# A graph layer on eight cores: another operand and another count for TensorE's spare products, and new sequences of calls on four engines

### What is the reference?

```python
h = jnp.maximum(_layernorm(x), 0.0)
x = x + gat(h, adj, W, a)          # per graph: 256 nodes, 128 features
h = jnp.maximum(_layernorm(x), 0.0)
x = x + gnn(h, adj, ...)

def gat(h, adj, W, a):
    h = h @ W
    e = leaky_relu(h @ (a1 + a2))[:, :, None]      # one score per row
    att = softmax(where(adj > 0, e, NEG), axis=2)
    return elu(att @ h)

def gnn(x, mask, ...):
    h = relu(bn1(conv1(x.T)))                      # 1 tap
    x_conv = relu(bn2(conv2(h)) + x.T)             # 17 taps, 128 x 128 each
    s = x @ w_se.T + b_se                          # 3 coordinates
    A = exp(-squared_distances(s)) * mask
    x_nmp = A @ relu(x @ w_msg.T + b_msg)
    return gru(input=concat([x_conv, x_nmp]), hidden=x)
```

### What was edited?

Two things. First, the spare products of `spare` take a column of ones, spread over 128 columns, for both operands, and the warm-up waits for the ones (set by VectorE) and no longer for the identity (made by GpSimd, which now clears pads before it); 17 of them stand ahead of `attention_weights` where there were 9. `late_spare` is as before. Second, the calls of TensorE, ScalarE and VectorE come in new sequences; the diff shows the first part of each, and the later parts (the interleaving of convolution, gates and aggregation) are permuted in the same way, with the same calls.

```diff
 # GpSimd
+            pads()
             constants()
-            pads()
             clear_rows()
 # TensorE
             def spare(n):
+                one = ones_raw[:, 0:1].to_broadcast([128, 128])
                 for _ in range(n):
-                    pe.matmul(P_hT[0][:, 0:128], ident[:, :], ident[:, :], start=True, stop=True)
+                    pe.matmul(P_hT[0][:, 0:128], one, one, start=True, stop=True)
...
             def warm_up(n):
-                pe.wait_ge(ident_ready, 1)
+                pe.wait_ge(ones_ready, 1)
                 spare(n)
...
-            warm_up(5)
+            warm_up(6)
+            spare(1)
+            spare(1)
+            spare(1)
+            spare(1)
+            spare(1)
+            spare(1)
+            spare(1)
             spare(1)
             spare(1)
             spare(1)
             spare(1)
             attention_weights()
-            spare(1)
-            spare(1)
             degrees(0)
+            neighbours(0)
             spare(1)
             spare(1)
             degrees(1)
-            neighbours(0)
             neighbours(1)
             tap_sum(0)
             project(0)
             project(1)
+            spare(1)
             tap_sum(1)
+            spare(1)
+            spare(1)
             tap_sum(2)
             tap_sum(3)
             late_spare(1)
+            degrees(2)
+            degrees(3)
             tap_sum(4)
-            spare(1)
             tap_sum(5)
-            degrees(2)
-            spare(1)
-            degrees(3)
-            spare(1)
             tap_sum(6)
             tap_sum(7)
+            spare(1)
+            spare(1)
+            spare(1)
+            spare(1)
+            spare(1)
             late_spare(1)
-            spare(1)
-            spare(1)
             spare(1)
             spare(1)
             spare(1)
             neighbours(2)
...
 # ScalarE
             table()
+            front(0)
             attention_weights()
             front(1)
-            front(0)
-            weights(0)
             sums_out(0)
             sums_out(1)
+            weights(0)
             far_part(0)
             far_part(1)
             elu(0)
+            hh_weights()
             elu(1)
             conv2_high(0)
-            hh_weights()
             front(2)
...
 # VectorE
             mask(0)
+            scores(0)
             mask(1)
             scores(1)
-            scores(0)
             leaky(0)
+            leads(0)
             kinds(0)
-            leads(0)
             logits(0)
+            statistics(2, x_sb, st0)
             row_shares(0)
-            statistics(2, x_sb, st0)
+            moments(2, st0, mv0)
+            variance(1, mv0, var0, var0_ready)
+            mask(2)
             attended(0)
-            moments(2, st0, mv0)
+            mask(3)
             attended(1)
-            variance(1, mv0, var0, var0_ready)
             grown(0)
-            mask(2)
             grown(1)
-            mask(3)
             residual(0)
...
```

More of the change, by code:

```diff
@@ L736, in _ @@
             late_spare(1)
+            degrees(2)
+            degrees(3)
             tap_sum(4)
-            spare(1)
             tap_sum(5)
-            degrees(2)
-            spare(1)
-            degrees(3)
-            spare(1)
             tap_sum(6)
             tap_sum(7)
-            late_spare(1)
             spare(1)
             spare(1)
+            spare(1)
+            spare(1)
+            spare(1)
+            late_spare(1)
             spare(1)
@@ L758, in _ @@
             messages(0)
+            messages(1)
             residual(0)
-            messages(1)
             common_high(0, 0, 1)
@@ L770, in _ @@
             common_low(0, 0, 1)
+            hidden(0, 0)
             common_low(0, 1, 2)
@@ L774, in _ @@
             common_low(0, 4, 5)
-            hidden(0, 0)
+            common_low(0, 5, 6)
+            common_low(0, 6, 7)
+            common_low(0, 7, 8)
+            common_low(0, 8, 9)
             conv2_parts(0, 9, 10)
             conv2_parts(0, 10, 11)
-            common_low(0, 5, 6)
             conv2_parts(0, 11, 12)
-            common_low(0, 6, 7)
             conv2_parts(0, 12, 13)
+            hidden(0, 2)
             conv2_parts(0, 13, 14)
             conv2_parts(0, 14, 15)
-            common_low(0, 7, 8)
             conv2_parts(0, 15, 16)
-            common_low(0, 8, 9)
             conv2_parts(0, 16, 17)
             conv2_parts(0, 17, 18)
+            features(0)
             conv2_parts(0, 18, 19)
@@ L791, in _ @@
             conv2_parts(0, 20, 21)
-            features(0)
+            hidden_state(2)
             conv2_parts(0, 21, 22)
             conv2_parts(0, 22, 23)
+            distances(0)
             conv2_parts(0, 23, 24)
[L796 to L799, removed]
             conv2_parts(0, 24, 25)
+            conv2_parts(0, 25, 26)
             messages(2)
@@ L803, in _ @@
             hidden(0, 1)
+            conv1(2)
+            aggregate(0)
+            aggregate(1)
             common_high(1, 0, 1)
             common_high(1, 1, 2)
+            features(1)
             common_high(1, 2, 3)
-            conv2_parts(0, 25, 26)
             common_high(1, 3, 4)
-            aggregate(0)
-            aggregate(1)
             common_high(1, 4, 5)
-            features(1)
             common_high(1, 5, 6)
             common_high(1, 6, 7)
+            nmp_gate(0, 0)
+            conv_gate_high(0, 0)
+            distances(1)
+            conv_gate_low(0, 0)
+            conv_gate_high(1, 0)
+            conv_gate_low(1, 0)
+            nmp_gate(0, 2)
             common_high(1, 7, 8)
             common_high(1, 8, 9)
+            conv_gate_high(0, 2)
+            conv_gate_low(0, 2)
+            conv_gate_high(1, 2)
+            conv_gate_low(1, 2)
             common_low(1, 0, 1)
+            nmp_gate(0, 1)
+            conv_gate_high(0, 1)
+            conv_gate_low(0, 1)
+            conv_gate_high(1, 1)
             common_low(1, 1, 2)
[L819 to L823, removed]
+            conv_gate_low(1, 1)
+            conv2_parts(1, 9, 10)
+            aggregate(2)
             common_low(1, 2, 3)
             common_low(1, 3, 4)
[L826 to L829, removed]
+            aggregate(3)
+            conv2_parts(1, 10, 11)
             common_low(1, 4, 5)
-            conv_gate_low(0, 1)
-            conv_gate_high(1, 1)
             common_low(1, 5, 6)
[L834 to L843, removed]
             conv2_parts(1, 11, 12)
-            residual(1)
-            aggregate(2)
-            aggregate(3)
             conv2_parts(1, 12, 13)
@@ L851, in _ @@
             conv2_parts(1, 15, 16)
+            common_low(1, 6, 7)
+            common_low(1, 7, 8)
+            common_low(1, 8, 9)
             conv2_parts(1, 16, 17)
@@ L855, in _ @@
             conv2_parts(1, 19, 20)
+            residual(1)
             conv2_parts(1, 20, 21)
@@ L870, in _ @@
             conv_gate_high(2, 2)
-            conv_gate_low(2, 2)
             nmp_candidate(3)
             conv_gate_high(3, 2)
+            conv_gate_low(2, 2)
+            conv_gate_low(3, 2)
             hidden_update(2)
-            conv_gate_low(3, 2)
             nmp_update(2)
@@ L1068, in _ @@
             conv2_high(2)
+            ih_weights()
             conv2_high(3)
             conv2_high(4)
-            ih_weights()
+            conv2_high(5)
             sums_out(2)
-            conv2_high(5)
             weights(1)
@@ L1085, in _ @@
             residual(0)
+            conv2_common(0)
             message(0)
-            conv2_common(0)
+            new_hidden(0)
             normalise(2, x1, rstd1, shift1, shift1_ready, n1, n1_ready[2])
@@ L1092, in _ @@
             affinity(1)
-            conv1_out(1)
+            hidden_high(2)
             affinity_high(0)
             affinity_high(1)
-            new_hidden(0)
-            hidden_high(2)
             message(1)
+            conv1_out(1)
             conv2_out(0)
             aggregated(0)
+            conv2_out(1)
             feature_rows(1)
-            conv2_out(1)
             diff_high(1)
@@ L1106, in _ @@
             reset_gate(0)
+            reset_gate(1)
             affinity_high(2)
             affinity_high(3)
+            new_state(0)
             update_gate(0)
-            reset_gate(1)
+            new_state(1)
+            update_gate(1)
+            aggregated(1)
             conv2_common(1)
-            update_gate(1)
-            new_state(0)
-            new_state(1)
             residual(1)
-            aggregated(1)
             conv2_out(2)
@@ L1122, in _ @@
             new_state(2)
+            new_state(3)
             update_gate(2)
-            new_state(3)
             update_gate(3)
@@ L1434, in _ @@
             statistics1(1)
+            conv2_low(0)
+            moments(1, st1, mv1)
+            kinds(1)
             moments(0, st1, mv1)
-            kinds(1)
-            moments(1, st1, mv1)
```

(37 more changed lines are left out.)

### Where does the old version spend its time?

The page is one execution under the profiler, slowest core; times in us unless marked ns, Lnnn a source line. Parts: engine busy times, 40 slices in busy tenths (PEclk is TensorE's granted clock), DMA queues, the critical chain, the costliest instruction groups (busy, mean ns, idle before and its releaser), DMA issues.

```text
span 73.7 us, 1742 instructions; the slowest of 8 cores (70.6 to 73.7 us)
## 1 busy us (share of the span) xinstructions
PE 65.0 (88%) x449; PEld 60.1 (82%) x449; DVE 49.6 (67%) x185; ACT 41.6 (56%) x95; POOL 16.6 (23%) x38
## 2 busy tenths in 40 slices
PE   0990899999996899999999999999999999999900
PEld 0990898799995679998999679997999999899800
DVE  1070274619994969999993078999998990446680
ACT  0610451257529998980359989799698600164720
POOL 4945865001979040000650000000000000000000
PEclk9999755599999999999999999999999999999998
DMA  0799989940001507600000000000000022000012
GB/s 0 205 159 268 292 245 343 310 143 0 0 9 20 87 4 93 120 0 13 0 4 0 0 0 0 0 0 9 0 0 0 0 84 71 0 0 0 0 43 103
DMA packets 3034, 4.85 MB, mean 66 GB/s; under 512 B 336, under 2 KB 1872, under 8 KB 3024
## 3 DMA queue, kind: packets, MB, share of 16 engines
q1 hardware_dynamic: 2016, 3.08, 13.8%
q0 software_dynamic: 576, 1.18, 8.2%
q10 hardware_dynamic: 432, 0.47, 2.9%
HBM read 4.21 MB, written 0.52 MB: 64 GB/s over the span
## 4 chain that ended last, share of the span: by engine, by line
PE 70%; DMA 8%; DVE 5%; POOL 4%; issue 4%; ACT 3%; ACTq 1%; DVEq 0%; POOLq 0%
PE bank L442 9%; PE bank L444 9%; PE bank L443 9%; DMA att_sb<-att 8%; PE bank L502 6%; POOL rstd L414 4%; PE bank L599 3%; PE bank L608 3%; PE bank L600 3%; PE bank L522 3%; PE bank L544 3%; PE bank L449 3%; PE bank L556 2%; PE bank L702 2%; PE bank L711 2%
## 5 line engine op out<-in xcount | busy, mean ns | idle before, releaser
L442 PE MATMUL bank<-diffH,w2H 128*128 128x256 f32 x34 | 10.2, 300 | 0.0
L449 PE MATMUL bank<-ident 128*128 128x128 f32 x42 | 8.4, 354 | 2.0 <-POOL ident L359 2.0
L414 POOL TENSOR_TENSOR rstd<-var,minus_half 128x4 f32<-128x4 f32 x4 | 6.2, 1540 | 15.6 <-DVE var L1164 15.6
L443 PE MATMUL bank<-diffH,w2L 128*128 128x256 f32 x34 | 9.6, 282 | 0.0
L444 PE MATMUL bank<-diffL,w2H 128*128 128x256 f32 x34 | 9.6, 282 | 0.0
L449 PEld LDWEIGHTS bank<-ident 128*128 128x128 f32 x42 | 7.3, 257 | 1.9 <-issue 1.9
L442 PEld LDWEIGHTS bank<-diffH,w2H 128*128 128x128 f32 x34 | 6.4, 189 | 0.5 <-issue 0.5
L502 PE MATMUL bank<-maskT,h 128*128 128x258 f32 x16 | 6.0, 527 | 0.8 <-ACT h L918 0.6
L443 PEld LDWEIGHTS bank<-diffH,w2L 128*128 128x128 f32 x34 | 6.4, 189 | 0.2 <-issue 0.2
L444 PEld LDWEIGHTS bank<-diffL,w2H 128*128 128x128 f32 x34 | 6.4, 189 | 0.0
L502 PEld LDWEIGHTS bank<-maskT,h 128*128 128x128 f32 x16 | 3.9, 263 | 2.0 <-issue 1.4
(11 more groups left out here) (177 smaller groups left out, 198.8 us busy)
## 6 DMA issues: line engine op xcount, KB each, us to landing
adjT_sb<-adjT SPq DMA_DIRECT2D x3, 256.0 KB, 9.4
w_raw<-conv SPq DMA_DIRECT2D x1, 576.0 KB, 9.5
w_raw<-conv SPq DMA_DIRECT2D x1, 512.0 KB, 7.2
out<-c SPq DMA_DIRECT2D x4, 128.0 KB, 1.9
ihH<-ih POOLq DMA_DIRECT2D x1, 384.0 KB, 5.3
ihL<-ih POOLq DMA_DIRECT2D x1, 384.0 KB, 4.9
adjT_sb<-adjT ACTq DMA_DIRECT2D x1, 256.0 KB, 7.4
x_sb<-tokens SPq DMA_DIRECT2D x1, 256.0 KB, 7.6
```

Of the source, the lines that this page charges most:

```text
L414: pool.tensor_tensor(result[:, t, b], var[:, t, b], minus_half[:, b], ALU.pow).then_inc(ready, 1)
L442: pe.matmul(result, wH, mH, start=start, stop=False, skip_group_check=shared)
L443: pe.matmul(result, wL, mH, start=False, stop=False, skip_group_check=shared)
L449: pe.matmul(P_hT[0][:, 0:128], ident[:, :], ident[:, :], start=True, stop=True)
```

### How long did it take before?

| | us |
|---|---|
| median of 3 runs | 75.49 (75.08 to 75.80) |
| profiled execution | 75.3 |
| its span (core 4, the slowest) | 73.7 |
| spans of the 8 cores | 70.6 to 73.7 |
| TensorE busy on core 4 | 65.0 (88%) |
| VectorE, ScalarE, GpSimd busy on core 4 | 49.6, 41.6, 16.6 |

### Faster or slower?

Faster: a run takes 3.0% less time than it did.

The changed kernel takes 73.19 us (median of 4; 72.81 to 73.53) against 75.28 us for the kernel before, measured beside it: ratio 0.9699, 95% interval 0.9612 to 0.9785. In a second measurement, later (experiment 7), it took 72.11 us against 75.33: ratio 0.9588, interval 0.9538 to 0.9638. So the change is faster by 3 to 4%; the two ratios differ by about 1%, and their intervals overlap a little. Ratios are taken over the undisturbed executions of both kernels alone, so they are not quite the ratios of the medians.

A forecast was written before the change was run, and what follows sets the result against it. TensorE was taken to set the end, through its clock and when its real work starts: 71.0 us for a full-speed core plus 1.6 beyond its span, less 0.5 for sequences, plus 0.7 for a slowing core: 72.8 us, range 71.2 to 75.0.

The forecast's parts named there:

- The prediction gave the sequences 0.5 us: New call orders on TensorE, ScalarE and VectorE: some 0.5 us off the forecast time.
- the clock that the products would keep: TensorE before the attention load: 17 spare products instead of 9 shorten core 4's 2.04 us gap by about 1 us.
- the full-clock cores before, at 70.6 to 71.0 us: Whole span: cores that kept full speed lie there; the forecast sum starts from 71.0 us for such a core.
- 2.7 us by which the slowest core was behind: Whole span: the slowest core's loss, which returns in the no-gain case, giving 75.3 us or, with new-order delays, 76.0.
- That TensorE idles 2.04 us for the attention load and then loses its clock: Core 4's front: nine spare products end at 5.56 us, the gap follows, then eight sum records take 3.79 us.
- The 17 should end at about 6.5 us: TensorE warm-up: 17 spare products, started on the ones set 0.6 us before the identity, end about then.
- The sums can start near 8 us: TensorE front: first neighbour sums start near 8 us, since ScalarE makes graph 0's activations before copying the attention weights.
- perhaps 1 us for the last neighbour sums: GpSimd's power starts earlier because VectorE computes the second variance before the attention output; perhaps 1 us gained.
- The 0.7 us added "because one of eight cores may still slow down": Whole execution: 0.7 us put on the forecast time for one of eight cores possibly still slowing down.

The follow-up runs named there:

- experiment 7: The whole changed kernel measured again, unaltered, beside the kernel before on a third chip: 72.11 us, ratio 0.9588.

### Why was the prediction right in its sum and wrong in its main reason?

**The time.** 72.8 us was forecast, 71.2 to 75.0 as the range, and faster by over 1% with 0.84. Measured were 73.19 us and, in a second measurement, 72.11 us: ratios 0.970 and 0.959 of the kernel before.

**The main cause of the outcome is the new sequences of calls, not the 17 spare products.** On one chip the whole change took 72.11 us and the new sequences with the old warm-up (9 products, on the identity) 72.08 us, both from 75.33. The prediction gave the sequences 0.5 us and laid the rest on the clock that the products would keep. That term is the one that failed: with the old warm-up kept, the sequences are worth 3.2 us there. That the sum came out all the same was luck in this respect: it took the full-clock cores before, at 70.6 to 71.0 us, as the level that the other cores would come back to, and by the sequences they came back to it too.

**The products do what was forecast for the clock, and it is not worth what was forecast in the time.** The forecast had 2.0 us for it (2.7 us by which the slowest core was behind, less the 0.7). With only the spare products changed, all eight cores did the first neighbour sums at full rate, and the time fell from 75.18 to 73.87 us (ratio 0.9815), by 1.3 us. The forecast rested on reading the 3.1 us between the slowest core before (73.7 us, clock 0.949) and the fastest (70.6 us, 1.000) as the price of the clock. Part of it was the price of late loads: with the products alone, the slowest core had a full clock and still took 72.3 us, since the degrees of graph 1 waited for its mask and the sums stood behind them, at 11.12 us. The two gains do not add: 1.3 us for the products alone, 3.2 for the sequences alone, 3.2 for both. Both bring back the front of the cores that were behind, and that this is the whole reason was not shown.

**That TensorE idles 2.04 us for the attention load and then loses its clock** fits core 4 alone. Three more cores of the kernel before lost clock (0, 3 and 6). Their attention products came at 5.94 to 6.20 us, with gaps of at most 0.35 us, and the clock fell only between 9.5 and 12.5 us, during or after a wait of 0.63 to 1.89 us for the mask of graph 1. Core 6, for instance:

```profile
5.94 0.63 PE L463 MATMUL bank<-att_sb 128*128 128x128 f32 x2
...
9.94 0.43 DVE L1142 TENSOR_SCALAR maskT<-adjT_sb 128x512 fp32r<-128x512 f32 x1 [2.52 <-DMA adjT_sb<-adjT]
...
10.52 0.80 PE L487 MATMUL bank<-maskT 128*128 128x2 f32 x4 [1.82 <-DVE maskT L1142]
```

What the four cores that lost clock share is that mask: VectorE made it at 9.2 to 9.9 us on them and at 8.0 to 8.7 us on the other four. So their common mark is the wait that stands ahead of all its sums, and the new sequence does the sums of graph 0 ahead of it.

**How the sequences gain: a late part and a front part.** The late part shortens the stretch from the first convolution record to the last TensorE record from 39.6 to 38.8 us on every core that kept its clock; put in alone, it took the median from 75.18 to 74.36 us.

The front part starts the sums of graph 0 at 8.0 to 9.6 us, ahead of the wait for graph 1's mask, where they had started at 9.4 to 11.3. Alone (with graph 0's activations made first), that move gave 0.6 us (74.78 from 75.42), as the reciprocal root on GpSimd then still started at 15.9 us and took 2.75 us. The new front makes the second variance before the attention output, and this power then starts at 13.8 to 15.0 us and takes 1.0 to 1.3 us. That a shorter power counts is seen where only the spare products were changed: one core had it at 1.08 us by chance and started the convolution 1.0 us sooner after its sums than the seven with 2.75 us. The move itself was not run alone.

In all, the convolution of the kernel before started at 27.2 to 27.7 us on four cores and at 28.5 to 30.4 us on the four that lost clock; with the new sequences and the old warm-up, at the 72.08 us above, it started at 26.7 to 27.9 us on all eight. So most of the gain is that no core is left behind. There a core at half rate in part of its sums ended at 70.0 us, among cores of 69.4 to 70.5 us. But one at half rate in all of them, in another profile of the same kernel, ended at 72.3 us, among cores of 69.1 to 70.4; its attention load had also come 2 us late.

**"The 17 should end at about 6.5 us"** (the spare products, fillers whose results nobody reads): they ended at 6.8 to 8.2 us, since on four cores TensorE ran them at half rate until 6.8 to 7.2 us. On core 6 the attention weights came only at 8.03 us, and VectorE waited 1.65 us for them. The sums of graph 0 could start at 8.84 us all the same, with the activations that no longer waited for those weights. No cost is seen in the time, as that core later waited longer for the load of graph 2's adjacency.

**"The sums can start near 8 us"**: nearly right, 8.02 to 9.60 us.

**That the earlier power gives "perhaps 1 us for the last neighbour sums"**: missed. The power came 4 us earlier on the slowest core, but the last sums started at 23.55 us. That is sooner than on the slowest core before (25.11) and later than on a full-clock one (21.92), from which the forecast had reckoned. The mask of graph 2 had moved ahead of the attention output, and waited 2.44 us for its load. With the masks of graphs 2 and 3 put back, that wait was gone and the convolution started at 26.6 to 27.7 us on all cores, at 71.88 us in all. Whether this beats the whole change stays open, as the two did not run on one chip.

**The 0.7 us added "because one of eight cores may still slow down"** were not needed for that: all eight cores did the first sums at full rate in both profiles of the whole change. Two cores (4 and 7) fell to half rate later, in 18 to 22 us, after the wait for graph 2's mask. They ended at 71.0 and 71.4 us, before the slowest core, which had a full clock.

**What stays open** is whether the 17 products protect against a bad case. With the masks back and the old warm-up, three cores stayed at half rate until about 14 us and the ratio was 0.9755, against 0.9581 with the products, on two chips; the whole change itself differed by 1.1% between two measurements. The trace shows that those three cores ended last, and that no core of any kernel with 17 products did its first sums at half rate.

### What carries over to other kernels?

When one core of eight is slow and its clock is low, look for what it waited for before the clock fell: the wait may cost as much as the clock, and a sequence that puts ready work ahead of the wait removes both. Ask of each gain whether it shortens the same stretch as another, and try the parts of a change alone on one chip before crediting either. Look at every slow core, not at the slowest alone: here only one of four showed the gap that was taken for the cause. In an in-order queue, be wary of putting what waits for a late load ahead of work that is ready: here the trace shows the delay, though its price in the time is not settled.

### What did the runs show of the hardware?

**The granted clock can read 1.00 while TensorE runs at half rate.** With the masks back and the old warm-up, core 0 read 1.00 in every stretch up to 14 us, and four records of the sums took 2.07 us where others took 1.11. The rate is only safely read from the length of equal products. Which level that was follows from the factor of 1.9: 1.2 instead of 2.4 GHz. The Trainium skill, "TensorE: Matmul & The Clock Gate", part "What's actually happening", says that the default state is the throttled one and that activity releases it. This case agrees: every core of every profile began its spare products at half rate (records 0.21 us apart, later 0.11), and after 9 products and a gap of 0.67 us core 0 had not yet risen. Its part "Seeing it yourself" warns that the clock's events in a profile are unreliable on this chip; the 1.00 beside 2.07 us is such a case.

**The same power on GpSimd, over 128x4 elements, took 1.0 to 1.3 us or 2.75 us, and VectorE's work beside it does not by itself tell which.** It took 2.75 us from 15.06 us on core 7 before, while VectorE made two masks, sums of two tensors and statistics without a pause, and 1.04 us on core 6 after, while VectorE stood waiting for a load. The Trainium skill, "GPSIMD Engine Reference", part "Specifications", says that GpSimd's interfaces to SBUF are shared with VectorE and contend with VectorE instructions that read two SBUF inputs or run in a two-port mode. Those two durations would agree with that. But on core 0 before it took 1.22 us beside the same VectorE instructions, at the same distances:

```profile
18.14 0.42 DVE L1250 SCALAR_TENSOR_TENSOR xsum<-y,x_sb 128x256 f32<-128x256 f32 x1
...
18.39 1.22 POOL L414 TENSOR_TENSOR rstd<-var,minus_half 128x4 f32<-128x4 f32 x1 [5.73 <-DVE var L1164]
...
18.48 0.42 DVE L1142 TENSOR_SCALAR maskT<-adjT_sb 128x512 fp32r<-128x512 f32 x1
```

And a later power on core 6 after took 1.05 us (from 22.02 us) beside products of two tensors on VectorE. Of the 32 profiled cores with the old order of the front, 27 had the long power and 5 one of 1.1 to 1.2 us; with the new order all 56 had 1.0 to 1.3 us. What decides between the two stays open.

**Two measurements gave the same kernel 0.970 and 0.959 of the kernel before.** Differences of that size between experiments of different chips are not read as effects here.
